# Attention scores from projected queries and keys, with the key bias added beside the maximum

## What was changed

The folded matrices and their parts are gone. Wq and Wk are turned once at the end of the embedding. For each pair TensorE makes q and k (one fp32 product each); y_h is q times the mixing row of the head, made by VectorE for heads 0 to 2 and by GpSimd for heads 3 to 7 and the remaining rows; the scores are y_h against k. The key bias is a product of 8 rows, which ScalarE copies out of PSUM and SyncE sends through DRAM into all 128 partitions. VectorE adds it to the scores, writes the negated sum into probs and takes its minimum in the same instruction, one for each of the 18 blocks of a pair; ScalarE takes the exponentials from probs in place. The order of the engines within a round is new: the y products no longer lie between the turns.

```diff
-                for h in range(H):
-                    pe.wait_ge(wkm_ready, h + 1)
-                    mm = pe.matmul(b_ps[:, h // 4, bass.ts(h % 4, D)], wq_sb[:, :], wkm[:, h, :],
-                                   start=True, stop=True, skip_group_check=True)
-                    if h % 4 == 3:
-                        mm.then_inc(b_ready, 1)
                 pe.wait_ge(wt_in, 16)
                 pe.wait_ge(consts, 1)
-                pe.wait_ge(centre_ready, 1)
-                pe.wait_ge(b_low, 2)
                 for n in range(LOADS + 2):
                     if n < LOADS:
                         project(n)
+                    if n == 1:
+                        pe.wait_ge(centre_ready, 1)
                     if 1 <= n <= LOADS:
                         centring_of(n - 1)
+                    if n == LOADS + 1:
+                        pe.wait_ge(rest_in, 16 * 6)
+                        pe.wait_ge(t_high, LOADS)
+                        pe.transpose(emb_ps[:, 0, 0:D], wq_sb[:, :], eye[:, :])
+                        pe.transpose(emb_ps[:, 0, D:2 * D], wk_sb[:, :], eye[:, :]).then_inc(qk_turned, 1)
                     if n >= 2:
                         variance(n - 2)
...
@@ -442,10 +431,8 @@
                 for s in range(2):
                     for m in range(IMG_LOAD):
                         dve.tensor_scalar(t_hi[:, s, m * L:m * L + 1], posb[:, 0:1], 1.0, None, ALU.mult)
-                for h in range(0, H, 4):
-                    dve.wait_ge(b_high, h // 4 + 1)
-                    dve.tensor_tensor(b_lo[:, h:h + 4, :], b_ps[:, h // 4, :].rearrange("p (a b) -> p a b", a=4),
-                                      b_hi[:, h:h + 4, :].bitcast(F32), ALU.subtract).then_inc(b_low, 1)
+                dve.tensor_scalar(mix4[:, :], col_sb[:, 3:3 + H], 0.25, None, ALU.mult)
+                dve.tensor_scalar(wb4[:, :], col_sb[:, 3 + H:3 + 2 * H], 0.25, None, ALU.mult)
...
+            @block.sync
+            def _(sp):
+                def spread_bias(p, par):
+                    fixed = isinstance(p, int)
+                    stored_, out_ = p * 2 + 2, p * 16 + 16
+                    in_, read_ = p * 48, (p - 1) * 6
+                    if not fixed:
+                        stored_, out_, in_, read_ = sp.snap(stored_), sp.snap(out_), sp.snap(in_), sp.snap(read_)
+                    after(sp, bias_in, in_)
+                    sp.wait_ge(cb_stored, stored_)
+                    sp.dma_start(cb_dram.rearrange("m h l -> h m l"), cb_sb[:, :, :]).then_inc(cb_out, 16)
+                    after(sp, max_ready, read_)
+                    sp.wait_ge(cb_out, out_)
+                    sp.dma_start(bias[:, par, :, :, :], cb_dram.partition_broadcast(128)).then_inc(bias_in, 16)
+                    for m in range(2):
+                        sp.dma_start(bias_rest[:, par, m, :],
+                                     cb_dram[m].unsqueeze(1).broadcast_to([H, LR, L])).then_inc(bias_in, 16)
+                def one_round(j, par):
+                    if has(j, 0, PAIRS - 3):
+                        spread_bias(j + 2, par)
+                spread_bias(0, 0)
+                spread_bias(1, 1)
+                rounds(sp, one_round)
             @block.gpsimd
...
                 def one_round(j, par):
+                    if has(j, 1, PAIRS):
+                        scale(j - 1, 1 - par, 1)
+                    if has(j, 0, PAIRS - 2):
+                        heads(j + 1, 1 - par)
                     if has(j, 0, PAIRS - 1):
-                        gather(j, par)
-                    if has(j, 0, PAIRS - 2):
-                        low_part(j + 1)
-                    if has(j, 0, PAIRS - 1):
-                        for m in range(2):
-                            scale(j, par, m)
-                def gather(j, par):
-                    y_stored_after(pool, j, Y_BY_VECTOR[-1])
-                    y_stored_after(pool, j, H - 1)
-                    pool.tensor_tensor(y_rest[:, :, :, :],
-                                       y[:, par, :, :].rearrange("d m (h l) -> d m h l", h=H)[:, :, :, LM:L],
-                                       ones[:, :].rearrange("d (h l) -> d h l", h=H).unsqueeze(1).broadcast_to([D, 2, H, LR]),
-                                       ALU.mult).then_inc(y_gathered, 1)
+                        scale(j, par, 0)
+                def heads(p, par):
+                    by_head = y[:, par, :, :].rearrange("d m (h l) -> d m h l", h=H)
+                    pool.wait_ge(q_copied, p + 1)
+                    for m in range(2):
+                        a = pool.tensor_tensor(by_head[:, m, HV:H, :],
+                                               q_sb[:, m, :].unsqueeze(1).broadcast_to([D, H - HV, L]),
+                                               mix4[:, HV:H].unsqueeze(2).broadcast_to([D, H - HV, L]), ALU.mult)
+                    a.then_inc(y_by_p, 1)
+                    pool.tensor_tensor(y_rest[:, par, :, :, :],
+                                       q_sb[:, :, LM:L].unsqueeze(2).broadcast_to([D, 2, H, LR]),
+                                       mix4[:, :].unsqueeze(1).unsqueeze(3).broadcast_to([D, 2, H, LR]),
+                                       ALU.mult).then_inc(y_by_p, 1)
...
-                def y_product(j, h):
-                    if h == 0:
-                        pe.wait_ge(split_done, j + 1)
-                        after(pe, added, j - 2)
-                    if h == 1:
-                        after(pe, v_stored, j)
-                        after(pe, v_rest_stored, j)
-                    if h >= 2:
-                        y_stored_after(pe, j, h - 2)
-                    out_ = ps[:, 7 - h % 2, 0:PAIR]
-                    pe.matmul(out_, b_hi[:, h, :], x_hi[:, :], start=True, stop=False)
-                    pe.matmul(out_, b_hi[:, h, :], x_lo[:, :], start=False, stop=False)
-                    pe.matmul(out_, b_lo[:, h, :], x_hi[:, :], start=False, stop=True).then_inc(y_ready, 1)
+                def queries(p):
+                    pe.matmul(ps[:, 6, 0:PAIR], wq_t[:, :], xn[:, bass.ds(p * PAIR, PAIR)],
+                              start=True, stop=True, skip_group_check=True).then_inc(q_ready, 1)
+                def keys(p):
+                    pe.matmul(ps[:, 7, 0:PAIR], wk_t[:, :], xn[:, bass.ds(p * PAIR, PAIR)],
+                              start=True, stop=True, skip_group_check=True).then_inc(k_ready, 1)
+                def key_bias(p, m):
+                    pe.matmul(ps[0:H, 6 + m, PAIR:PAIR + L], wb4[:, :], xn[:, bass.ds(p * PAIR + m * L, L)],
+                              start=True, stop=True, skip_group_check=True).then_inc(cb_ready, 1)
                 def values(j):
-                    y_stored_after(pe, j, H - 1)
-                    y_stored_after(pe, j, H - 2)
+                    pe.wait_ge(x_copied, j + 1)
+                    pe.wait_ge(q_copied, j + 1)
+                    pe.wait_ge(y_by_v, (j + 1) * HV)
                     for part in range(2):
                         for m in range(2):
...
                 def scores(j, par, m, g):
-                    if g == 2:
-                        pe.wait_ge(y_gathered, j + 1)
+                    if (m, g) == (0, 0):
+                        pe.wait_ge(k_stored, j + 1)
+                    if (m, g) == (0, 1):
+                        pe.wait_ge(y_by_p, j * 2 + 1)
+                    if (m, g) == (0, 2):
+                        pe.wait_ge(y_by_p, j * 2 + 2)
                     for t in range(3 * g, 3 * g + 3):
-                        queries = (y[:, par, m, t * L:t * L + LM] if t < H
-                                   else y_rest[:, m, :, :].rearrange("d h l -> d (h l)"))
-                        mm = pe.matmul(ps[:, 3 * m + g, bass.ts(t % 3, L)], queries,
-                                       xn[:, bass.ds(j * PAIR + m * L, L)], start=True, stop=True,
-                                       skip_group_check=True)
+                        of = (y[:, par, m, t * L:t * L + LM] if t < H
+                              else y_rest[:, par, m, :, :].rearrange("d h l -> d (h l)"))
+                        mm = pe.matmul(ps[:, 3 * m + g, bass.ts(t % 3, L)], of, k_sb[:, par, m, :],
+                                       start=True, stop=True, skip_group_check=True)
...
                 def turn(j, par, m, g):
                     if g == 0:
                         pe.wait_ge(probs_ready, j * 2 + m + 1)
-                        if has(j, 0, PAIRS - 2):
-                            pe.wait_ge(exp_done, (j + 1) * 2 + m + 1)
+                    if has(j, 0, PAIRS - 2):
+                        pe.wait_ge(max_ready, (j + 1) * 6 + 3 * m + g + 1)
                     out_ = ps[:, 3 * m + g, :]
                     if g < 2:
...
-                    for what, *arg in ORDER:
-                        if what == "s" and has(j, 0, PAIRS - 1):
-                            scores(j, par, *arg)
-                        if what == "y" and has(j, 0, PAIRS - 2):
```

(190 more changed lines are left out.)

87 lines of the change are left out of this document (41 added, 46 removed).

## The computation

```python
q = x @ Wq.T
k = x @ Wk.T
v = (x @ Wv.T).reshape(b, l, h, dh).transpose(0, 2, 1, 3)
scores = jnp.einsum('bld,hd,bsd->bhls', q, mixing, k)   # every head uses all 128 features, weighted by its mixing row
cb = jnp.einsum('bsd,hd->bhs', x, Wb)                   # a bias for each key and head
scores = (scores + cb[:, :, None, :]) / scale           # scale = sqrt(128 / 8) = 4
probs = jax.nn.softmax(scores, axis=-1)
ctx = jnp.einsum('bhls,bhsd->bhld', probs, v)
return ctx @ Wd.T + bd
```

## Where the time went without the edit

| | |
|---|---|
| time, median of 3 | 1106.46 us (1106.17 to 1106.66) |
| profiled execution | 1103.8 us, its span 1102.0 us |
| PE busy | 1011.1 us (92%) |
| DVE busy | 703.4 us (64%) |
| ACT busy | 635.4 us (58%) |
| POOL busy | 592.8 us (54%) |
| from 250 to 400 us | PE 149.14 busy, DVE 100.23, ACT 105.81, POOL 78.75; granted clock 1.00 |

### Profiler output for the unedited kernel

One profiled execution on the slowest core, in us unless ns is written; L12 is line 12 of the kernel. 1 busy time (PEld: TensorE's weight loads), 2 busy tenths in 40 slices (PEclk: granted clock), 3 DMA queues, 4 the chain that ended last, 5 costly groups with the idle time before them and its releaser, 6 DMA issues. The chain is left out here.

```text
span 1102.0 us, 25586 instructions
## 1 busy us (share of the span) xinstructions
PE 1011.1 (92%) x7070; PEld 914.2 (83%) x7071; DVE 703.4 (64%) x1702; ACT 635.4 (58%) x2197; POOL 592.8 (54%) x630
## 2 busy tenths in 40 slices
PE   6999689999999999999997995789898898989987
PEld 5878579999999999999996971679797888978987
DVE  3555556666666666666664449667676666766666
ACT  2333447777777777777775433356574554656655
POOL 1444335555555555555554517647675566776656
PEclk9999989999999999999998885799999999999999
DMA  9776000000000000000002100233332233323332
GB/s 337 240 247 232 0 1 2 1 0 0 0 0 0 0 0 0 0 0 0 0 0 77 46 2 16 75 107 117 109 125 87 92 111 100 125 94 116 116 117 88
DMA packets 23152, 76.62 MB, mean 70 GB/s; under 512 B 2810, under 2 KB 5626, under 8 KB 22778
## 3 DMA queue, kind: packets, MB, share of 16 engines
q1 hardware_dynamic: 21016, 70.28, 18.9%
q10 hardware_dynamic: 2018, 5.13, 1.2%
HBM read 70.09 MB, written 5.31 MB: 68 GB/s over the span
## 5 line engine op out<-in xcount | busy, mean ns | idle before, releaser
L1175 POOL TENSOR_TENSOR hidden_lo<-hidden,hidden_hi 128x384 fp32r<-128x384 f32 x216 | 240.4, 1113 | 134.3 <-ACT hidden_hi L1287 132.3
L740 ACT ACTIVATE probs<-attn_ps,neg_max 128x144 f32<-128x144 f32 x576 | 209.1, 423 | 45.5 <-DVE neg_max L801 45.5
L1345 DVE TENSOR_TENSOR silu<-silu,gates 128x384 f32<-128x384 f32 x192 | 126.5, 659 | 99.3 <-ACT silu L1273 54.8
L1287 ACT ACTIVATE hidden_hi<-hidden 128x384 fp32r<-128x384 f32 x216 | 113.2, 524 | 79.7 <-DVE hidden L1316 70.2
L1273 ACT ACTIVATE silu<-g_ps 128x384 f32<-128x384 f32 x216 | 105.2, 487 | 86.2 <-PE g_ps L1215 84.2
L740 ACT ACTIVATION_READ_ACCUMULATOR probs<-attn_ps,neg_max 128x1 f32 x576 | 143.9, 250 | 0.0
L639 PE MATMUL attn_ps<-xn,y 128*128 (+1 forms) x1024 | 141.5, 287 | 0.0
L639 PEld LDWEIGHTS attn_ps<-xn,y 128*128 128x128 f32 x1024 | 135.0, 191 | 3.1
L584 POOL TENSOR_TENSOR probs<-probs,inv_sum 128x1152 f32<-128x1152 f32 x64 | 135.2, 2113 | 0.0
L1316 DVE TENSOR_TENSOR hidden<-silu,u_ps 128x384 f32<-128x384 f32 x216 | 119.6, 554 | 16.8 <-PE u_ps L1215 3.0
L582 POOL TENSOR_TENSOR rest<-probs,inv_sum 128x144 f32<-128x144 f32 x64 | 27.5, 430 | 182.0 <-DVE inv_sum L781 182.0
(11 more groups left out here) (175 smaller groups left out, 2430.7 us busy)
## 6 DMA issues: line engine op xcount, KB each, us to landing
gates<-gates_dram SPq DMA_DIRECT2D x96, 384.0 KB, 4.0
patches<-xp SPq DMA_DIRECT2D x32, 858.0 KB, 4.7
out<-resid ACTq DMA_DIRECT2D x6, 768.0 KB, 3.6
gu_raw<-egu_t SPq DMA_DIRECT2D x1, 2176.0 KB, 8.5
down_raw<-ed_t SPq DMA_DIRECT2D x1, 1088.0 KB, 10.7
gates_dram<-gate_t_sb SPq DMA_DIRECT2D x18, 32.0 KB
wt_sb<-w_tok SPq DMA_DIRECT2D x1, 384.0 KB, 3.9
posb<-pos SPq DMA_DIRECT2D x1, 72.0 KB, 4.4
```

The lines of the kernel that those rows point to most:

```text
L740: a = act.activation(probs[:, par, m, t, :], ps[:, 3 * m + g, bass.ts(t % 3, L)], ACT.Exp, bias=neg_max[:, par, m, t:t + 1], accum_out=row ...
L1175: pool.tensor_tensor(hidden_lo[:, s, :], hidden[:, s % 2, :], hidden_hi[:, s, :].bitcast(F32), ALU.subtract).then_inc(hidden_split, 1)
L1287: act.activation(hidden_hi[:, s, :], hidden[:, s % 2, :], ACT.Identity).then_inc(hidden_high, 1)
L1345: dve.tensor_tensor(silu[:, s % 2, :], silu[:, s % 2, :], gates[:, bass.ds(b + s * XC, XC)], ALU.mult).then_inc(gates_free if last else ga ...
```

## Timing with the edit

Change in run time: -2.8%.

The changed kernel takes 1075.39 us, the median of four runs (1068.59 to 1080.96), against 1106.36 us for the kernel before in four runs. The ratio is 0.9717, its 95% interval 0.966 to 0.9774. The profiled execution took 1076.34 us with a span of 1074.6 us.

The account below looks back on a forecast made before the run. VectorE's chain was to bound each attention round at 13.5 us, in place of a full TensorE at 14.0. From 1106.5 us, 16 for 31 rounds and 4 ahead of the embedding were subtracted: 1086 us, range 1050 to 1130.

Parts of the forecast that it names:

- TensorE full before; 3.1 us go and 1.5 us come: Attention round: TensorE without gaps in 14.0 us; 24 y passes leave, queries, keys and key biases come, about 12.4 us needed.
- VectorE's chain sets the new round, at 13.5 us: New attention round: VectorE's 10.8 us of work plus about 2.7 us idle for the last context and values.
- 31 rounds save 0.5 us each: Attention rounds: each falls from 14.0 to 13.5 us, saving 16 us in all.
- Ahead of the embedding 4 us are gained: Kernel start: TensorE no longer waits for b_lo until 11.9 us; patches landed at about 8 us set the start.
- No gain at the start of attention, as the first bias takes two transfers in a row: Start of attention: eight y products of pair 0 go, but the first bias's two successive transfers leave no gain.
- The way to a slower kernel, by VectorE's chain of 14.9 us a round: Attention rounds: addition with minimum and readout step by 0.40 us, not 0.32; kernel takes 1130 us; chance of slower 0.33.

## Review

### Why the time fell, and where the prediction was right and wrong

The main cause: TensorE was full in the old round of attention (13.96 us busy of 14.03), the change takes 1.23 us of work from it, and the new round is 13.02 us. 24 passes of the y products went, 3.1 us at 0.13 us each; queries, keys and key biases came, 1.86 us. With the query and key products made twice in the changed kernel, TensorE had 0.97 us more a round, the round was 13.98 us and the kernel took 1102.8 us, against 1075.4 us for the changed kernel and 1105.1 us for the kernel before, run beside it: the gain is TensorE time.

The new order of the engines belongs to it. The new instruction on VectorE adds the bias to the scores, writes them out of PSUM and takes their minimum, so a bank is free once the minimum is taken, and a third of the exponentials can run in the next round, where ScalarE would wait. With these six of the 18 exponentials put back into their own round, and the turns of the probabilities waiting for them, the same instructions took 1174.0 us. A round was then 15.0 us at full clock, and 16.6 us where the granted clock fell after TensorE's wait of 2.17 us (0.56 over the 3.9 us behind it), as it did in most rounds. Both changes were made at once, so this run does not say what the order costs without the longer wait. And in the kernel before, with its old order, leaving out two of three y passes (1.7 us of TensorE's busy time) shortened the round by 0.5 us only, to 1089.8 us for the kernel, because the turns then waited 0.80 us for exponentials.

Point by point:

- **TensorE full before; 3.1 us go and 1.5 us come.** The fullness and the 3.1 us are right. What came was undersized: 1.86 us, not 1.5. A key bias of 8 output rows and a query product hold TensorE for 0.93 us. With the key bias left out altogether TensorE's work fell by 1.0 us a round, 0.5 us for each of these two small products instead of the 0.25 estimated, and the kernel took 1061.2 us.
- **Step that failed: VectorE's chain sets the new round, at 13.5 us.** The addition with minimum was put at 0.32 us (0.26 for 144 elements and 0.06 for the readout). It starts every 0.23 us, as the pass and its readout overlap their neighbours; 18 of them are 4.1 us, not 5.8. The six small memsets, put at 0.5 us together, are records of 0.06 us that run beside an addition. VectorE's work is 8.8 us a round, not 10.8, and less than the 9.5 before; its idle time for the last context and the values, put at 2.7 us, was 2.9. With all three of VectorE's head products moved to GpSimd the round fell by 0.45 us, to 12.57 us in which TensorE was busy throughout, and the kernel took 1065.1 us; had VectorE's chain set it, about 1.3 us would have gone. What sets the new round is TensorE's work, 12.73 us of 13.02, with 0.28 us of waiting for a copy by VectorE.
- **31 rounds save 0.5 us each.** They save 30.3 us in all, about 1.0 each, so the largest term, 16 us, was half of what it measured. The direction was right because TensorE was the limit of the old round and lost work. That the time still lies in the range is in part luck: the rounds saved 14 us more than forecast, and the rest 7 us less, with 2.8 us gained ahead of the first values instead of 4, and 5.7 us lost behind the last ones.
- **Ahead of the embedding 4 us are gained.** Wrong. The first embedding pass starts 1.55 us earlier (10.36 instead of 11.91 us), when its patches land, not at about 8 us. And it comes to an engine that has done nothing for 10 us. The groups of embedding passes in their first 4 us, after and then before:

```profile
L364 PE MATMUL emb_ps<-patches,wt_sb 128*128 128x286 f32 x8 | 4.1, 700 | 10.4 <-DMA patches<-xp 10.4
```

```profile
L369 PE MATMUL emb_ps<-patches,wt_sb 128*128 128x286 f32 x17 | 4.3, 408 | 1.6 <-DVE b_lo L447 1.6
```

  The first 24 passes take from 10.36 to 18.98 us, and before from 11.91 to 18.04. The products of the folded matrices, made from 6.7 to 10.3 us, ran just ahead of the embedding; without them the passes are slow at first, and the embedding ends about 1 us later than before. The transfers were as fast in both stretches (415 and 395 GB/s).
- **No gain at the start of attention, as the first bias takes two transfers in a row.** There was one: from the last var_inv pass of the embedding (133.3 and 134.3 us) to the first values product it is 12.5 us before and 8.7 after. The first transfers run beside the first queries, keys and values.
- **Not foreseen: the end of attention.** From the last values product to the last projection it takes 5.0 us more. With no new pair to fill the round, the deferred exponentials, GpSimd's scaling and the turns stand in a row; the last rounds of the kernel after, on TensorE:

```profile
563.15 1.97 PE L670 MATMUL attn_ps<-eye,probs 128*128 128x128 f32 x8 [3.53 <-POOL last_rest L601]
...
569.97 1.30 PE L645 MATMUL attn_ps<-ctx_sb,wd_sb 128*128 128x288 f32 x2 [0.50 <-ACT ctx_sb L782]
```

```profile
563.00:569.90 6.90, 6.32 (x48) 4.65 (x48) 0.69 (x1) 1.61 (x5) 0.10 (x1) 0.50 0.01 2
```

  After that wait of 3.53 us the granted clock was 0.50, the 1.2 GHz level, until the attention ended; in the kernel before it was 1.00 there. The same work, from the turns of the last image to the start of the last projection, takes 6.8 us here (563.15 to 569.97 us) and 3.9 us in the kernel before (594.23 to 598.09 us), so 3.0 of the 5.0 us go with the lower clock. The Trainium skill, TensorE: Matmul & The Clock Gate, in the part on the clock gate, says that an idle array falls to half of its 2.4 GHz; this row agrees.
- **The way to a slower kernel, by VectorE's chain of 14.9 us a round.** It needed the addition with minimum at 0.40 us; it is 0.23, and VectorE's work is 8.8 us a round.

### What to carry to other kernels

Before passes are taken off a full engine, look for the wait that they cover: here two thirds of the y passes were worth 0.5 us a round in the old order, with the wait for the exponentials behind them. An instruction that empties PSUM earlier can be worth more than its own time, since it frees the order of two other engines; its price is paid once, at the end of the pipeline, 5.0 us here, of which 3.0 go with the lower clock after a wait of 3.53 us. For a chain of short instructions take the distance between starts, not the duration and not a sum of parts: 0.23 us against records of 0.30 and 0.08.

### What had not been expected of the hardware

A product with 8 output rows costs TensorE no less than one with many more: two products of 144 columns by 8 rows took 1.0 us out of a round when left out, where the query product of 288 columns by 128 rows takes 0.49 us alone (346.63 to 347.12 us in that run), and a score product of 144 columns by 128 rows 0.245 us in a row of eight.

The first 24 embedding passes took 2.5 us longer in a kernel whose TensorE had been idle until then, although the granted clock in the records is 1.00 in that stretch; the clock's own rows do not show it, the durations (700 against 408 ns) do. All five traces of the changed kernel and its variants have it, with 8.3 to 9.0 us for these 24 passes and the two centring passes beside them; the two traces that make the folded matrices just ahead have 6.1 us. The idle time ahead of them is the difference that the traces show; no run put other work there.

The runs of the changed kernel spread more than those before, and the mean granted clock goes with them: 1068.59 us at 0.956, 1074.45 at 0.950, 1076.34 at 0.946, 1080.96 at 0.941. The kernel before stayed within 1106.17 to 1106.66 us in its first four runs. In 13 later runs it ranged over 6.5 us (1101.64 to 1108.15), which is still half of the 12.4 us of the four runs of the changed kernel. Which stretches differ was not looked into.
